# Row statistics of two of four layer norms moved from VectorE to ScalarE, and one normalization three half-steps later

### What does this kernel compute?

```python
def _layernorm(x, axis=-1, eps=1e-05):
    m = jnp.mean(x, axis=axis, keepdims=True)
    v = jnp.var(x, axis=axis, keepdims=True)
    return (x - m) / jnp.sqrt(v + eps)

def _rmsnorm(x, w):                      # in front of the mixer
    var = jnp.mean(x * x, axis=-1, keepdims=True)
    return x * lax.rsqrt(var + EPS) * w

def step(h, inp):                        # the scan: 256 channels x 32 states, 512 steps
    ut, dtt, Bt, Ct = inp
    dA = jnp.exp(dtt[..., None] * A)
    h = dA * h + dtt[..., None] * Bt[:, None, :] * ut[..., None]
    y = jnp.einsum('bdn,bn->bd', h, Ct)
    return (h, y)

h = jax.nn.silu(_tlin(x, w1_w, w1_s)) * _tlin(x, w2_w, w2_s)      # feed-forward
h = jax.nn.gelu(_tlin(h, h1_w, h1_s), approximate=False)
h = jax.nn.gelu(_tlin(h, h2_w, h2_s), approximate=False)
return _tlin(h, w3_w, w3_s)

x = x + _layernorm(_L0_attn_ref(_layernorm(x), ...))              # reference(): first layer
x = x + _layernorm(_L0_ffn_ref(_layernorm(x), ...))
x = x + _layernorm(_L1_attn_ref(_layernorm(x), ...))              # second layer
x = x + _layernorm(_L1_ffn_ref(_layernorm(x), ...))
```

### Which lines change?

The mean and the variance of the norm ahead of the mixer (index 1) and of the norm behind the feed-forward part (index 3) are made by ScalarE. A Copy pass with scale -1/D accumulates minus the mean of each row, and a Square pass with that as its bias accumulates the sum of squared deviations; each pass is four activations, one for each 128x128 tile, and the elements that they write are overwritten later. GpSimd's small operations take D times the variance instead of the variance. The mixer's own normalization on ScalarE moves from half-step 3 to 6, the transpose of its result on TensorE from 5 to 8, and the copy out of PSUM from 6 to 9. The statistics of the feed-forward output stand at half-step 27 on ScalarE instead of 24 on VectorE, and GpSimd's `f_add` moves from 25 to 28.

```diff
--- before.py
+++ after.py
@@ -141,7 +141,8 @@
     st = sb("ln_stats", [P, 4, TJ, 6])
     mv = sb("ln_mean_var", [P, 4, TJ, 2])
     rs = sb("ln_rstd", [P, 4, TJ])
-    nm = sb("ln_minus_mean", [P, 2, TJ])
+    nm = sb("ln_minus_mean", [P, 4, TJ])
+    dev = sb("ln_square_dev", [P, 4, TJ])
     nb = sb("ln_bias", [P, 2, TJ])
     rx = sb("ln_rstd_x", [P, 2, TJ])
     bx = sb("ln_bias_x", [P, 2, TJ])
@@ -197,8 +198,8 @@
     mo_var = signal("gpsimd", "mo_var", 4, 4)
     mo_added = signal("gpsimd", "mo_added", 1, 1)
 
-    a_stats = signal("vector", "a_stats", 2)
-    a_var = signal("gpsimd", "a_var", 8)
+    a_stats = signal("scalar", "a_stats", 2)
+    a_var = signal("gpsimd", "a_var", 7)
     a_rstd = signal("gpsimd", "a_rstd")
     a_norm = signal("scalar", "a_norm")
     h_norm = signal("scalar", "h_norm")
@@ -248,7 +249,7 @@
     g2_gelu = signal("scalar", "g2_gelu", 1, 2)
     f3_ready = signal("tensor", "f3_ready", 1, 2)
     f3_read = signal("vector", "f3_read", 1, 2)
-    fo_stats = signal("vector", "fo_stats", 2, 4)
+    fo_stats = signal("scalar", "fo_stats", 2, 4)
     fo_var = signal("gpsimd", "fo_var", 4, 8)
     fo_added = signal("gpsimd", "fo_added", 1, 2)
 
@@ -525,7 +526,7 @@
                 last.then_inc(f3_ready.sem, 1)
 
         def prepare(s, b, at):
-            if at == 5:
+            if at == 8:
                 turn(s)
             if at in (15, 16, 17, 18):
                 project_u(s, 0, at - 15)
@@ -603,6 +604,29 @@
                                             scale=scale[:, j:j + 1])
             return last
 
+        def stats(s, at, src, over, done):
+
+            for j in range(TJ):
+                last = nc.scalar.activation(over(j), src(j), ACT.Copy, scale=-1.0 / D,
+                                            accum_out=nm[:, at, j:j + 1])
+            last.then_inc(done.sem, 1)
+            act.wait_ge(done.sem, done.at(s, 1))
+            hold(act)
+            for j in range(TJ):
+                last = nc.scalar.activation(over(j), src(j), ACT.Square, bias=nm[:, at, j:j + 1],
+                                            accum_out=dev[:, at, j:j + 1])
+            last.then_inc(done.sem, 1)
+
+        def a_stat(s):
+            act.wait_ge(a_rstd.sem, a_rstd.at(s - 1))
+            hold(act)
+            stats(s, 1, lambda j: Xj(s, j), lambda j: rn[:, j, :], a_stats)
+
+        def f_out_stats(s):
+            act.wait_ge(f3_read.sem, f3_read.at(s))
+            hold(act)
+            stats(s, 3, lambda j: fo[:, j, :], lambda j: fr[:, 0, j * D:(j + 1) * D], fo_stats)
+
         def a_normalize(s):
             act.wait_ge(a_rstd.sem, a_rstd.at(s))
             hold(act)
@@ -703,6 +727,8 @@
             if m == 0:
 
                 act.wait_ge(used.sem, used.at(used_step))
+                if ready is f1_ready:
+                    act.wait_ge(fo_stats.sem, fo_stats.at(s - 1))
             nc.scalar.activation(fr[:, m, :], p_f[:, :], ACT.Copy,
                                  scale=W(scale)[:, m:m + 1]).then_inc(read.sem, 1)
 
@@ -711,9 +737,11 @@
             nc.scalar.activation(to[:, :, :], fr[:, :, :], func).then_inc(done.sem, 1)
 
         def prepare(s, b, at):
-            if at == 3:
+            if at == 0:
+                a_stat(s)
+            if at == 6:
                 a_normalize(s)
-            if at == 6:
+            if at == 9:
                 copy_turned(s)
             if at in (19, 24):
                 read_uz(s, b, (19, 24).index(at))
@@ -748,6 +776,8 @@
         def feed_end(s, at):
             if at in (6, 9, 12, 15):
                 f_read(g2_ready, g2_read, "h2_s", g1_gelu, s, s, (at - 6) // 3)
+            if at == 27:
+                f_out_stats(s)
             if at == 15:
                 f_activate(s, g2_read, g2_gelu, fg, ACT.Gelu)
 
@@ -826,10 +856,6 @@
             dve.wait_ge(mo_read.sem, mo_read.at(s))
             stats(s, 0, lambda j: mo[:, j, :], mo_stats)
 
-        def a_stat(s):
-            dve.wait_ge(a_rstd.sem, a_rstd.at(s - 1))
-            stats(s, 1, lambda j: Xj(s, j), a_stats)
-
         def softplus_mask(s, b):
 
             dve.wait_ge(sp_ln.sem, sp_ln.at(s))
@@ -869,18 +895,14 @@
                                            scalar=W("w2_s")[:, m:m + 1], in1=fr[:, m, :],
                                            op0=ALU.mult, op1=ALU.mult).then_inc(f_gated.sem, 1)
 
-        def f_out_stats(s):
+        def f_out_scale(s):
             dve.wait_ge(f3_ready.sem, f3_ready.at(s))
             dve.wait_ge(fo_added.sem, fo_added.at(s - 1))
             nc.vector.tensor_tensor(fo[:, :, :], p_f[:, :].rearrange("p (j d) -> p j d", j=TJ),
                                     W("w3_s").rearrange("p (a d) -> p a d", a=1).broadcast_to([P, TJ, D]),
                                     ALU.mult).then_inc(f3_read.sem, 1)
-            dve.wait_ge(f3_read.sem, f3_read.at(s))
-            stats(s, 3, lambda j: fo[:, j, :], fo_stats)
 
         def prepare(s, b, at):
-            if at == 0:
-                a_stat(s)
             if at == 39:
                 softplus_mask(s, b)
 
@@ -892,7 +914,7 @@
 
         def feed_end(s, at):
             if at == 24:
-                f_out_stats(s)
+                f_out_scale(s)
 
         def mix_end(s, b, at):
             if at == 7:
@@ -935,27 +957,29 @@
 
             pool.wait_ge(stats.sem, stats.at(s))
             hold(pool)
-            nc.gpsimd.tensor_scalar(to, mv[:, at, :, 1], LN_EPS, None, ALU.add).then_inc(var.sem, 1)
+            if at in (0, 2):
+                nc.gpsimd.tensor_scalar(to, mv[:, at, :, 1], LN_EPS, None, ALU.add).then_inc(var.sem, 1)
+            else:
+                nc.gpsimd.tensor_scalar(to, dev[:, at, :], 1.0 / D, LN_EPS, ALU.mult, ALU.add).then_inc(var.sem, 1)
             pool.wait_ge(var.sem, var.at(s, 1))
             nc.gpsimd.tensor_tensor(to, to, half_neg[:, :], ALU.pow).then_inc(var.sem, 1)
 
         def a_scales(s, b):
 
 
-            r, v = rx[:, b, :], mv[:, 1, :, 1]
+            r, v = rx[:, b, :], dev[:, 1, :]
             pool.wait_ge(a_norm.sem, a_norm.at(s - 1))
             pool.wait_ge(h_norm.sem, h_norm.at(s - 2))
             rstd(s, 1, a_stats, a_var, r)
-            nc.gpsimd.tensor_scalar(nm[:, 0, :], mv[:, 1, :, 0], -1.0, None, ALU.mult).then_inc(a_var.sem, 1)
-            pool.wait_ge(a_var.sem, a_var.at(s, 3))
+            pool.wait_ge(a_var.sem, a_var.at(s, 2))
             nc.gpsimd.tensor_tensor(tmp[:, :], r, r, ALU.mult).then_inc(a_var.sem, 1)
-            nc.gpsimd.tensor_tensor(bx[:, b, :], nm[:, 0, :], r, ALU.mult).then_inc(a_var.sem, 1)
+            nc.gpsimd.tensor_tensor(bx[:, b, :], nm[:, 1, :], r, ALU.mult).then_inc(a_var.sem, 1)
+            pool.wait_ge(a_var.sem, a_var.at(s, 4))
+            nc.gpsimd.tensor_tensor(tmp[:, :], tmp[:, :], v, ALU.mult).then_inc(a_var.sem, 1)
             pool.wait_ge(a_var.sem, a_var.at(s, 5))
-            nc.gpsimd.tensor_tensor(tmp[:, :], tmp[:, :], v, ALU.mult).then_inc(a_var.sem, 1)
+            hold(pool)
+            nc.gpsimd.tensor_scalar(tmp[:, :], tmp[:, :], 1.0 / D, RMS_EPS, ALU.mult, ALU.add).then_inc(a_var.sem, 1)
             pool.wait_ge(a_var.sem, a_var.at(s, 6))
-            hold(pool)
-            nc.gpsimd.tensor_scalar(tmp[:, :], tmp[:, :], RMS_EPS, None, ALU.add).then_inc(a_var.sem, 1)
-            pool.wait_ge(a_var.sem, a_var.at(s, 7))
             nc.gpsimd.tensor_tensor(tmp[:, :], tmp[:, :], half_neg[:, :], ALU.pow).then_inc(a_var.sem, 1)
             pool.wait_ge(a_var.sem, a_var.at(s))
             nc.gpsimd.tensor_tensor(s2[:, :], tmp[:, :], r, ALU.mult)
@@ -1018,8 +1042,12 @@
 
         def normalize(s, t, at, var):
             pool.wait_ge(var.sem, var.at(s, 2))
-            nc.gpsimd.tensor_tensor(t, t, mv[:, at, :, 0:1].broadcast_to([P, TJ, D]), ALU.subtract)\
-                .then_inc(var.sem, 1)
+            if at == 0:
+                nc.gpsimd.tensor_tensor(t, t, mv[:, at, :, 0:1].broadcast_to([P, TJ, D]), ALU.subtract)\
+                    .then_inc(var.sem, 1)
+            else:
+                nc.gpsimd.tensor_tensor(t, t, nm[:, at, :].unsqueeze(2).broadcast_to([P, TJ, D]), ALU.add)\
+                    .then_inc(var.sem, 1)
             pool.wait_ge(var.sem, var.at(s, 3))
             nc.gpsimd.tensor_tensor(t, t, rs[:, at, :].unsqueeze(2).broadcast_to([P, TJ, D]), ALU.mult)\
                 .then_inc(var.sem, 1)
@@ -1041,9 +1069,9 @@
         def f_scales(s):
             pool.wait_ge(f_norm.sem, f_norm.at(s - 1))
             rstd(s, 2, f_stats, f_var, rs[:, 2, :])
-            nc.gpsimd.tensor_scalar(nm[:, 1, :], mv[:, 2, :, 0], -1.0, None, ALU.mult).then_inc(f_var.sem, 1)
+            nc.gpsimd.tensor_scalar(nm[:, 2, :], mv[:, 2, :, 0], -1.0, None, ALU.mult).then_inc(f_var.sem, 1)
             pool.wait_ge(f_var.sem, f_var.at(s))
-            nc.gpsimd.tensor_tensor(nb[:, 1, :], nm[:, 1, :], rs[:, 2, :], ALU.mult).then_inc(f_rstd.sem, 1)
```

(3 more changed lines are left out.)

### What does the profiler show before the change?

How to read it: one execution, slowest core, us unless ns; L and a number is a source line. 1 busy time by engine, 2 the same in 40 slices (tenths; PEclk the granted TensorE clock), 3 DMA queues, 4 the chain that set the end, 5 groups by cost and what they waited for, 6 DMA issues and landing times. The chain is left out here.

```text
span 4353.2 us, 52924 instructions
## 1 busy us (share of the span) xinstructions
PE 3686.2 (85%) x12710; PEld 1304.4 (30%) x12710; DVE 3496.3 (80%) x5399; ACT 2353.1 (54%) x3591; POOL 2101.7 (48%) x1358
## 2 busy tenths in 40 slices
PE   3888878888788887888886699999999969999999
PEld 0222222222222222222222133333333324444444
DVE  2998999989999899998981588788888857667766
ACT  2665566755666556665662166666666623333333
POOL 2877788777887788877881122122222210000000
PEclk7898888988889888998898599899989879999999
DMA  3111111111111111111110211111111100000000
GB/s 116 56 48 64 64 56 43 49 62 65 55 42 51 61 65 54 42 53 59 65 54 32 81 58 42 49 59 44 46 59 54 41 23 6 5 5 5 5 8 8
DMA packets 104363, 201.81 MB, mean 46 GB/s; under 512 B 7406, under 2 KB 30846, under 8 KB 103710
## 3 DMA queue, kind: packets, MB, share of 16 engines
q1 hardware_dynamic: 104094, 199.47, 13.3%
HBM read 161.22 MB, written 37.29 MB: 46 GB/s over the span
## 5 line engine op out<-in xcount | busy, mean ns | idle before, releaser
L1009 POOL TENSOR_TENSOR state<-state,c_rep 128x1024 f32<-128x1024 f32 x512 | 1203.4, 2359 | 414.6 <-DVE state L854 388.2
L854 DVE TENSOR_TENSOR_SCAN state<-decay,p_drive 128x1024 f32<-128x1024 f32 x512 | 1170.7, 2287 | 57.2 <-DVE p_drive L846 17.2
L1692 DVE TENSOR_REDUCE row_max<-p_scores 128x1 f32<-128x512 f32 x1088 | 685.5, 679 | 160.2 <-PE p_scores L1438 158.4
L1586 ACT ACTIVATE probs_T<-p_scores_T 128x512 f32<-128x512 f32 x1024 | 563.6, 597 | 342.6 <-PE p_scores_T L1456 337.9
L687 ACT ACTIVATE decay<-dt_rep,a_neg 128x511 f32<-128x511 f32 x1030 | 672.6, 711 | 111.1 <-DVE state L854 102.9
L846 DVE TENSOR_TENSOR p_drive<-dtu_rep,p_b 128x1024 f32<-128x1024 f32 x512 | 627.0, 1225 | 91.4 <-DMA dtu_rep<-dt_scratch 29.3
L450 PE MATMUL p_y<-state,w 128*32 128x512 f32 x2064 | 618.3, 682 | 0.0
L439 PE MATMUL p_b<-b_parts,pick_b 128*128 128x512 bf16 x514 | 218.5, 426 | 341.0 <-DVE p_drive L846 339.8
L1438 PE MATMUL p_scores<-k_stack,q_stack 72*128 72x512 bf16 x1088 | 454.4, 430 | 31.2 <-DMA q_stack<-q_k_scratch 20.3
L1456 PE MATMUL p_scores_T<-q_stack,k_stack 75*128 75x512 bf16 x1024 | 413.1, 413 | 56.3 <-DMA q_stack<-minus_max_parts 44.7
L706 ACT ACTIVATE ffn_raw<-p_ffn,w 128x512 f32<-128x512 f32 x208 | 142.4, 685 | 500.5 <-PE p_ffn L510 250.5
(11 more groups left out here) (231 smaller groups left out, 4794.2 us busy)
## 6 DMA issues: line engine op xcount, KB each, us to landing
c_rep<-c_scratch SPq DMA_DIRECT2D x136, 256.0 KB
dt_rep<-dt_scratch SPq DMA_DIRECT2D x132, 256.0 KB
dtu_rep<-dt_scratch SPq DMA_DIRECT2D x132, 256.0 KB
k_stack<-q_k_scratch SPq DMA_DIRECT2D x216, 96.0 KB
q_stack<-q_k_scratch SPq DMA_DIRECT2D x216, 96.0 KB
dt_scratch<-dt_dtu SPq DMA_DIRECT2D x34, 512.0 KB, 5.4
q_k_scratch<-q_k_parts SPq DMA_DIRECT2D x36, 384.0 KB, 2.8
w<-w_in SPq DMA_DIRECT2D x1, 4456.0 KB, 14.4
```

Of the source, the lines that this page charges most:

```text
L854: nc.vector.tensor_tensor_scan(flat(pair(hs, j)), flat(pair(dA, j)), flat(p_dr[:, :, :]), 0.0, ALU.mult, ALU.add).then_inc(scanned.sem, 1)
L1009: nc.gpsimd.tensor_tensor(pair(hs, j), pair(hs, j), crep[:, j % NG0, :].unsqueeze(1).broadcast_to([P, 2, T]), ALU.mult)\
L1586: nc.scalar.activation(pt[:, i % RP, :], p_st[i % 2][:, :], ACT.Exp).then_inc(exped.sem, 1)
L1692: nc.vector.tensor_reduce(mx[:, j, h:h + 1], p_s[i % 3][:, :], AX.X, ALU.max).then_inc(maxed.sem, 1)
```

### What were the times without the change?

| what | value |
|---|---|
| median of 3 runs | 4353.52 us (4337.27 to 4358.25) |
| the profiled execution: its own time | 4354.97 us |
| the profiled execution: its span | 4353.2 us |
| VectorE (DVE) busy over the span | 80% |
| TensorE (PE) busy | 85% |
| ScalarE (ACT) busy | 54% |
| GpSimd (POOL) busy | 48% |

### What happened to the run time?

New time over old: 1.0133, so slower.

The changed kernel takes 4408.19 us (median of four runs, 4388.30 to 4419.62) where the kernel before takes 4350.17 us (four runs as well). The ratio is 1.0133 with a 95% interval of 1.0099 to 1.0167: it is slower by 1.3%. The profiled execution took 4410.16 us, with a span of 4408.3 us.

A forecast was written before the change was run, and what follows sets the result against it. It took VectorE to set the pace in the first layer, with hardly a gap. 53 - 11 - 4 + 5 = 43 us less gave about 4310 us, range 4284 to 4345 us.

The forecast's parts named there:

- 53 us of VectorE's time saved: First layer's loop, 16 steps: both groups of row statistics leave VectorE, 3.3 us a step, 53 us in all.
- 11 us of new waits: First layer's loop: 0.7 us of new waiting allowed a step, as ScalarE's delay and earlier VectorE nearly use up 5.5 us.
- 4 us at the ends: Prologue and last steps, where nothing hides the longer chain: 4 us allowed.
- the slack: Softplus chain: GpSimd's first piece ended at 1128.72, VectorE wanted it at 1134.24, leaving 5.5 us.
- The term of 1.92 us a step: Loop step: VectorE's row statistics of the feed-forward output, 0.52 + 0.87 + 0.15 + 0.38 us, waits included, are saved.
- The term of 1.38 us: Loop step: VectorE's row statistics of the residual, 0.85 + 0.15 + 0.38 us, are saved.
- ScalarE's price: ScalarE's eight small passes for a group: 3.3 us, from four Identity passes at 1.65 us, if accumulation costs nothing.
- Its own way to a slower kernel: Accumulating passes at three times an Identity pass: 9.9 us burst, VectorE waits 6.3 us a step; chance of slower 0.08.
- The transpose's 5 us: Transpose moved out of TensorE's way before VectorE's wait for the last state sums: at most 0.6 us each, 5 us in all.

### Why was the prediction wrong?

The prediction was 4310 us, 43 us less than before: 53 us of VectorE's time saved in the first layer's loop, less 11 us of new waits and 4 us at the ends, plus 5 us for the transpose that moved. The time was 4408 us. VectorE's work did fall, by 47 us in the loop. But between 300 and 2200 us its waits in three places, for TensorE as far as the profile names the releaser, grew by 72 us: 5.1 us a step where the prediction allowed 0.7.

In each of the loop's 16 steps (64 half-steps each) VectorE makes 32 scans, counted from 0 here, and the other engines prepare the next sequence. Part of that is the softplus chain, which makes dt: ScalarE's exp, GpSimd's first piece, a masking on VectorE, GpSimd's sum of dt.

**The main cause.** Behind half-step 24 VectorE was not alone in setting the pace of the step. GpSimd's softplus chain was as long to within 0.4 us, and the change starts it later. From its first piece to its sum of dt GpSimd works through the chain and the state multiplications between without a gap; then ScalarE copies z, TensorE does the second projection and the third of four feed-forward products, and VectorE multiplies that product (the third gating). Starts in us after scan 12 of the same step, mean of steps 3 to 15:

| kernel | ScalarE's exp | GpSimd's first piece | GpSimd's dt sum | third gating |
|---|---|---|---|---|
| before | 19.6 | 21.8 | 43.7 | 49.0 |
| the change | 22.8 | 24.4 | 46.3 | 52.1 |
| only GpSimd's addition later | 19.9 | 24.2 | 46.1 | 52.6 |
| only the eight passes | 23.0 | 24.4 | 46.3 | 51.8 |
| passes at half-step 23 | 19.8 | 21.1 | 43.0 | 49.0 |
| the same, splitting of B behind the chain | 19.7 | 21.0 | 39.5 | 45.9 |

The first piece is 2.6 us late with the change, and the gating 3.1 us. Either edit alone makes it so: with nothing but GpSimd's addition of the feed-forward output moved from half-step 25 to 28 the kernel took 4407.89 us, and with nothing but eight passes on ScalarE whose results nobody reads it took 4387.60 us, both against 4347.81. And with the chain shortened, by putting GpSimd's splitting of B behind it, and with the passes and the addition earlier, the same two norms on ScalarE took 4302.99 us against 4354.25.

**TensorE's clock adds to it.** From the end of GpSimd's sum to the end of the third product 2.7 us pass where TensorE runs at its full clock, 2.4 GHz, and 4.5 where it runs at half. In the kernel before it is 2.7 us in every step, in the changed kernel 3.5 to 4.1 in eleven steps of sixteen, and with GpSimd's addition alone later 4.1 to 4.5 in fourteen, where about 1.4 of the 3.6 us that the interval behind scan 23 grew by go with it. In the changed kernel's eleven GpSimd's first piece is 1.4 to 1.9 us late and 2.9 to 3.5 us of waiting stand before the gating. So an estimate from these times puts about 1 us of that wait on the clock and the rest on the chain. In every third step the first piece is some 4 us late, the third product takes its 2.7 us, and no wait stands there, since VectorE has lost its time before. No experiment sets the clock, and why it falls where it does is open.

**The step that failed** is the slack. The prediction took 5.5 us, from the end of GpSimd's first piece to VectorE's masking, as what a late chain may use up before VectorE waits, and allowed 0.7 us a step for the rest. That is the slack of one consumer. The chain goes on behind it, and at its end, in the kernel before, this is what the timeline shows:

```profile
1149.46 0.60 ACT L638 ACTIVATE z<-p_pre 128x512 f32<-128x512 f32 x1 [7.82 <-POOL dt_dtu L986]
...
1151.08 1.02 PE L492 MATMUL p_ffn<-ffn_in_T,w 128*128 128x512 f32 x2
...
1152.50 0.72 DVE L868 SCALAR_TENSOR_TENSOR ffn_gated<-p_ffn,w,ffn_raw 128x512 f32<-128x512 f32 x1
```

The product is ready at 1151.08 + 1.02 = 1152.10, and VectorE takes it at 1152.50: 0.4 us of slack, and in every other step 0.1. No wait stands there in the kernel before, because VectorE came just after. The same place in the changed kernel, with the product at less than the full clock:

```profile
1159.32 0.60 ACT L662 ACTIVATE z<-p_pre 128x512 f32<-128x512 f32 x1 [8.15 <-POOL dt_dtu L1010]
...
1160.94 1.83 PE L493 MATMUL p_ffn<-ffn_in_T,w 128*128 128x512 f32 x2
...
1162.81 0.75 DVE L894 SCALAR_TENSOR_TENSOR ffn_gated<-p_ffn,w,ffn_raw 128x512 f32<-128x512 f32 x1 [2.97 <-PE p_ffn L493]
```

**The term of 1.92 us a step** for the feed-forward norm was thus for the most part not on the path. VectorE did save 1.7 us there. But with the passes at half-step 23, where ScalarE had been waiting, the step took 50.95 us from scan 12 to 24 on the mean, against 50.96 before: 50.0 where TensorE's products in front of the gating ran at the full clock, 52.1 where they ran at half. The Trainium skill's page Perfetto Trace Analysis, section Identifying the Most-Contended Engine, says to take the engine with the highest occupancy and optimize that first. In the loop that is VectorE, 1983 of 2179 us, and the trace shows where the rule ends: from GpSimd's first piece to the third gating, 27 us of a step of 136, another chain was equally long. The next section of that page of the Trainium skill, Optimization Strategy, does say that the most contended engine can change in the course of a kernel. Here what sets the pace changes within one step.

**The term of 1.38 us** for the norm ahead of the mixer was nearly right: the interval behind the first scan fell by 1.18 us a step in every trace of a kernel that has it on ScalarE, and with that half of the change alone the loop was 29 us shorter. The kernel's time did not show it, 4341.52 us against 4347.81 with a ratio of 0.9979 to 1.0022.

**ScalarE's price was right, its way was not.** The eight passes took 3.0 us where 3.3 were estimated. The prediction had them reach VectorE through its masking; they reach it by TensorE's list. (Its own way to a slower kernel, near 4400 us, needed passes of 9.9 us, so that the time came close to it is chance.) TensorE works its list in order: a feed-forward product waits for ScalarE to read the one before, ScalarE is still in the softplus, and behind the product stand the state sums that VectorE wants next. In the changed kernel:

```profile
1137.42 1.12 PE L484 MATMUL p_ffn<-ffn_in_T,w 128*128 128x512 f32 x2 [1.52 <-ACT ffn_raw L732]
...
1140.85 1.05 PE L451 MATMUL p_y<-state,w 128*32 128x512 f32 x4
...
1142.05 0.75 DVE L848 SCALAR_TENSOR_TENSOR u<-u,w,p_y 128x512 f32<-128x512 f32 x1 [1.78 <-PE p_y L451]
```

In a step like this one scans 17 to 20 take 15.0 us where they took 14.0. In every third step they take 19.8 to 20.0, and there TensorE runs at half its clock for 11 us (the column before the last two is the granted clock) and VectorE waits before a multiplication, too:

```profile
1268.20:1279.50 11.30, 10.83 (x18) 2.32 (x20) 7.69 (x6) 8.01 (x11) 8.38 (x5) 0.50 0.03 12
```

```profile
1275.14 1.23 DVE L872 TENSOR_TENSOR p_drive<-dtu_rep,p_b 128x1024 f32<-128x1024 f32 x1 [2.65 <-remote]
```

Together that is the mean loss of 2.9 us between scans 17 and 20: 1 us a step by the order of TensorE's list, the rest in the steps with the low clock. It stayed (16.59 us instead of 14.01) when the splitting of B was put behind the chain in the changed kernel, while the loss behind scan 23 went, and the kernel took 4376.11 us against 4347.45.

**The transpose's 5 us** did not come: the interval from scan 3 to 4, in which VectorE waits for the last state sums, is 7.26 us instead of 7.33.

**The rest of the 58 us.** In the traces the loop adds 27 us, the last steps 9, and the attention stage of the second layer 23. Why the attention, with unchanged code, is longer behind the changed first layer is open. What goes with it is TensorE's clock. The clock records of each trace tell how long the stage ran at 1.2 GHz instead of 2.4: 188 us where it took 1047.9 us (the eight passes alone), 228 us where it took 1064.1 (before), 272 us where it took 1087.4 (the change), 320 us where it took 1107.8 (the change with the splitting of B later). One trace does not fit: with the first norm alone on ScalarE it is 215 us at 1.2 GHz and 1078.5 us, and there ScalarE has a wait of its own. These are single executions, and no experiment here sets the clock's pattern.

### What carries over to other kernels?

An engine without gaps is not by that the one that sets the time: ask at each place where it takes something from another engine how long that had been ready, and follow the producer's chain to its end, since 0.4 us of slack there made 1.7 us of saved work worth little or nothing. Work that is moved to an idle engine must be placed against the chain that runs through that engine, and so must a small piece that is moved only to keep step: three half-steps' delay of one addition cost as much as the whole change. When a place does not work, shorten the chain and try again: the same two norms on ScalarE, with the passes and the addition four and three half-steps earlier and the splitting of B behind the chain, gave 1.3% where they had cost 1.3%. And look at single steps before you trust a mean over them: the mean of 50.95 us, as good as unchanged, was one of 50.0 and 52.1.

### What did the runs show of the hardware?

- An accumulating pass on ScalarE comes with an instruction of its own that reads the accumulator, 0.19 us each. It overlaps its neighbours: four Copy passes with their readings begin 0.29 to 0.30 us apart, four Square passes 0.38 to 0.40.
- VectorE's masking, which takes both inputs from SBUF, lasts 2.52 us (median) in the kernel before and 1.36 us with the passes earlier and the splitting of B behind the chain. GpSimd works beside it in both. What differs is how long the GpSimd instruction in front still runs when the masking starts: 1.4 us in the kernel before (masking from 1134.24 to 1136.76), 0.3 in that run, and the masking ends 1.1 us after that instruction in both. The GpSimd instruction that starts meanwhile takes 3.3 us in both, 1.0 longer than the same instruction where no masking is beside it. First the kernel before, then that run:

```profile
1133.33 2.34 POOL L1009 TENSOR_TENSOR state<-state,c_rep 128x1024 f32<-128x1024 f32 x1
```

```profile
1094.13 2.36 POOL L1004 TENSOR_TENSOR layer_out<-layer_out,dt_dtu 128x1024 f32<-128x1024 f32 x1
...
1096.22 1.36 DVE L867 SCALAR_TENSOR_TENSOR z<-dt_dtu,z 128x1024 f32<-128x1024 f32 x1
1096.46 3.32 POOL L1037 TENSOR_TENSOR state<-state,c_rep 128x1024 f32<-128x1024 f32 x1
```

  The Trainium skill's page SBUF — State Buffer, section Who interferes with whom, has a rule for it: a VectorE instruction with two inputs in SBUF contends with a GpSimd instruction that reads SBUF. The traces agree: the masking is held up for as long as the instruction in front runs, and holds up the next one by 1.0 us.
- A kernel without any edit that concerns it can gain a wait in a later stage: with the first norm alone on ScalarE, ScalarE stood still seven times for up to 7.8 us in the attention, once in two sequences, and in no other trace here. What it waits for the profile doesn't show.
